# An LSTM of 1,024 steps: a scan for the low part of h, input products in blocks of 128 steps, and two-element sums

### What does this kernel compute?

```python
xW = jnp.einsum('ntd,dg->ntg', x, Wx) + b
c0 = jnp.zeros_like(h0)
def step(carry, xw_t):
    prev_h, prev_c = carry
    a = xw_t + prev_h @ Wh
    i = jax.nn.sigmoid(a[:, :Hdim])
    f = jax.nn.sigmoid(a[:, Hdim:2 * Hdim])
    o = jax.nn.sigmoid(a[:, 2 * Hdim:3 * Hdim])
    g = jnp.tanh(a[:, 3 * Hdim:])
    next_c = f * prev_c + i * g
    next_h = o * jnp.tanh(next_c)
    return ((next_h, next_c), next_h)
...
x = x + lstm_scan(x, h0, Wx, Wh, b)
```

### What does the change do?

`h_low` becomes one scan over 16 elements, four for each element of h: 1, times tanh(c), times (1 + tanh(o)) less the high part, times 2^13. For it ACT takes the cell's tanh a second time, into `low_by`, and `h_whole` makes h without the factor 2^13. Beyond the first two groups, input products are made for eight groups (128 steps, 256 columns) at a time, in 16 of every 128 steps, and ACT reads them in chunks of that size. The three parts of the inputs of f and g go into one column, so their sums have two elements in place of three. Of the matmuls of i with the high weights, one in place of two stands ahead of the wait for the low part. The multipliers of the cell's scan move to PSUM.

```diff
-        h_parts = sb("h_parts", [P, M, 2, B], F16)
-
-        sum_by = sb("sum_by", [P, N, X_PARTS])
+
+
+        low_by = sb("low_by", [P, N, 4])
+        h_all = sb("h_all", [P, 36], F16)
+
+        sum_by = sb("sum_by", [P, N, 2])
         h_ring = sb("h_ring", [P, U, M, B])
         tanh_o = sb("tanh_o", [P, M, B])
-        o_gate = sb("o_gate", [P, M, B])
         c_half = sb("c_half", [P, N])
 
-
-        scan_in = sb("scan_in", [P, N, 3, 2])
+        scan_plus = sb("scan_plus", [P, N, 3])
         out_sb = sb("out_sb", [P, LAG + T, M, B])
 
         f_bank = bank("f_ps")
...
-        f_cols, g_cols = (a[:, 0:N * X_PARTS] for a in (f_bank, g_bank))
-        f_ps, g_ps = (a.rearrange("p (m b s) -> p m s b", m=M, s=X_PARTS) for a in (f_cols, g_cols))
+        f_cols, g_cols = (a[:, 0:N * 2] for a in (f_bank, g_bank))
+        f_ps, g_ps = (a.rearrange("p (m b s) -> p m s b", m=M, s=2) for a in (f_cols, g_cols))
         i_ps, o_ps = (a[:, 0:M * B].rearrange("p (m j b) -> p m j b", m=M, j=1) for a in (i_bank, o_bank))
 
-        f_sums = f_sum_bank[:, 0:N * X_PARTS]
-        f_sum = f_sums[:, 2::X_PARTS]
-        tanh_f = f_sum_bank[:, N * X_PARTS:N * (X_PARTS + 1)]
+        f_sums = f_sum_bank[:, 0:N * 2]
+        f_sum = f_sums[:, 1::2]
+        tanh_f = f_sum_bank[:, N * 2:N * 3]
         scan_out = c_bank[:, 0:N * 3]
         cell = c_bank[:, 2:N * 3:3]
         tanh_c = tanh_c_bank[:, 0:N]
-        g_sums = tanh_c_bank[:, N:N * (1 + X_PARTS)]
-        g_sum = g_sums[:, 2::X_PARTS]
-        scan_flat = scan_in[:].rearrange("p n e s -> p (n e s)")
-        scan_by = scan_flat[:, 0::2]
-        scan_plus = scan_flat[:, 1::2]
-
-        scan_g = scan_in[:].rearrange("p n e s -> p n (e s)")[:, :, 1:4:2]
-        scan_i = scan_flat[:, 2::6]
-        scan_carry = scan_flat[:, 5::6]
+        g_sums = tanh_c_bank[:, N:N * 3]
+        g_sum = g_sums[:, 1::2]
+        scan_by = c_bank[:, N * 3:N * 6]
+        scan_i = scan_by[:, 1::3]
+
+        blocks = [(r, min(r + BLOCK, R)) for r in range(AHEAD, R, BLOCK)]
+        first_ps = xw_ps[:, 0:C * AHEAD * UB].rearrange("p (c n) -> p c n", c=C)
+
+        def chunk_ps(j, chunk):
+            first, last = blocks[j]
+            at = chunk % 2 * BLOCK * UB
+            return xw_ps[:, at:at + (last - first) * UB]
+
+
+        h_low_out = h_all[:, 0:N * 4]
+        h_minus = h_all[:, 19:19 + N * 4]
+        h_parts = h_all[:].rearrange("p (s x) -> p s x", s=2)[:, :, 3:18:4].rearrange("p s (m b) -> p s m b", m=M)
...
-            def put_beside(ps, g, u, start):
-
-                x = xw_sb[:, :, u // HALF, g, u % HALF]
-                pe.matmul(ps[:, :, 1:3], ident[:], x[:, :, 0:2], start=start, stop=False, skip_group_check=True)
-                return pe.matmul(ps[:, :, 2], ident[:], x[:, :, 2], start=False, stop=not start, skip_group_check=True)
-
-            def put_one(ps, g, u, start):
+            def put(ps, g, u, start):
+
                 for part in range(X_PARTS):
-                    mm = pe.matmul(ps, ident[:], xw_sb[:, :, u // HALF, g:g + 1, u % HALF, part], start=(start and part == 0),
+                    mm = pe.matmul(ps, ident[:], xw_sb[:, :, u // HALF, g, u % HALF, part], start=(start and part == 0),
                                    stop=(not start and part == X_PARTS - 1), skip_group_check=True)
                 return mm
 
             def low_weights(ps, g):
                 for k in range(M):
                     for m in range(M):
-                        pe.matmul(ps[:, m, 1], w_tile(w_lo, m, g, k), h_parts[:, k, 1],
+                        pe.matmul(ps[:, m, 1], w_tile(w_lo, m, g, k), h_parts[:, 1, k],
                                   start=False, stop=False, skip_group_check=True)
 
             def both_parts(ps, g):
                 for k in range(M):
                     for m in range(M):
-                        mm = pe.matmul(ps[:, m, 0:2], w_tile(w_hi, m, g, k), h_parts[:, k],
+                        mm = pe.matmul(ps[:, m, 0:2], w_tile(w_hi, m, g, k), h_parts[:, :, k],
                                        start=False, stop=(k == M - 1), skip_group_check=True)
                 return mm
 
-            def high_part(ps, w, g, halves=range(M)):
-                for k in halves:
-                    for m in range(M):
-                        pe.matmul(ps[:, m, 0], w_tile(w, m, g, k), h_parts[:, k, 1],
-                                  start=False, stop=False, skip_group_check=True)
+            def high_part(ps, w, g, first=0, last=M * M):
+                for n in range(first, last):
+                    k, m = divmod(n, M)
+                    pe.matmul(ps[:, m, 0], w_tile(w, m, g, k), h_parts[:, 1, k],
+                              start=False, stop=False, skip_group_check=True)
 
             def low_part(ps, g):
                 for k in range(M):
                     for m in range(M):
-                        mm = pe.matmul(ps[:, m, 0], w_last[:, k, [O, I].index(g), m * P:(m + 1) * P], h_parts[:, k, 0],
+                        mm = pe.matmul(ps[:, m, 0], w_last[:, k, [O, I].index(g), m * P:(m + 1) * P], h_parts[:, 0, k],
                                        start=False, stop=(k == M - 1), skip_group_check=True)
                 return mm
 
-            def input_product(chunk, k, ts, n):
+            def input_product(out, chunk, k, first, last):
                 m, g = divmod(chunk, 4)
-                return pe.matmul(xw_ps[:, chunk * n * B:(chunk + 1) * n * B], w_tile(wx_sb, m, g, k),
-                                 x_sb[:, ts, k, :], start=(k == 0), stop=(k == KD - 1))
-
-            def step(r, u, inputs):
+                return pe.matmul(out, w_tile(wx_sb, m, g, k), x_sb[:, LAG + first * U:LAG + last * U, k, :],
+                                 start=(k == 0), stop=(k == KD - 1))
+
+            def step(r, u):
 
                 t = r * U + u
                 u_next = (u + 1) % U
                 if u_next % HALF == 0:
                     pe.wait_ge(xw_cut, 2 * r + u // HALF + 2)
                 pe.wait_ge(f_sum_done, t + 1)
-                put_beside(f_ps, F, u_next, True)
+                put(f_ps[:, :, 1], F, u_next, True)
                 pe.wait_ge(g_sum_done, t + 1)
-                put_beside(g_ps, G, u_next, True)
-                if inputs:
-
-                    chunk, k = divmod(u, KD)
+                put(g_ps[:, :, 1], G, u_next, True)
+                j, n = divmod(t, BLOCK * U)
+                if n < C * KD and blocks[j:]:
+
+                    chunk, k = divmod(n, KD)
                     if t == 0:
                         pe.wait_ge(xw_whole_done, 2 * M * AHEAD)
                     elif k == 0:
-                        pe.wait_ge(xw_read, C * r + chunk)
-                    mm = input_product(chunk, k, slice((r + AHEAD) * U + LAG, (r + AHEAD + 1) * U + LAG), U)
+                        pe.wait_ge(xw_read, C * j + chunk)
+                    mm = input_product(chunk_ps(j, chunk), chunk, k, *blocks[j])
                     if k == KD - 1:
                         mm.then_inc(xw_done, 1)
                 pe.wait_ge(cell_in_done, 2 * (t + 1))
-                put_one(i_ps, I, u_next, True)
+                put(i_ps[:, :, 0], I, u_next, True)
                 pe.wait_ge(tanh_o_done, t + 1)
-                put_one(o_ps, O, u_next, True)
-                pe.wait_ge(h_hi_done, t + 1)
+                put(o_ps[:, :, 0], O, u_next, True)
+                pe.wait_ge(h_hi_done, 2 * (t + 1))
                 low_weights(f_ps, F)
                 low_weights(g_ps, G)
-                high_part(i_ps, w_hi, I, halves=range(1))
+                high_part(i_ps, w_hi, I, last=1)
                 pe.wait_ge(h_lo_done, t + 1)
                 both_parts(f_ps, F).then_inc(f_done, 1)
                 both_parts(g_ps, G).then_inc(g_done, 1)
-                high_part(i_ps, w_hi, I, halves=range(1, M))
+                high_part(i_ps, w_hi, I, first=1)
                 high_part(i_ps, w_lo, I)
                 low_part(i_ps, I).then_inc(i_done, 1)
                 high_part(o_ps, w_hi, O)
...
                 act.wait_ge(g_sum_done, t + 1)
-                act.activation(scan_g, g_sum.unsqueeze(2).to_broadcast(scan_g.shape), ACT.Tanh, scale=unscale_reg)\
+                act.activation(scan_plus[:, :, 0:2], g_sum.unsqueeze(2).to_broadcast([P, N, 2]), ACT.Tanh, scale=unscale_reg)\
                    .then_inc(tanh_g_done, 1)
...
-
-            def input_sums(n):
-
-                r, chunk = divmod(n, C)
-                act.wait_ge(xw_done, 1 + n + 1)
-                act.activation(xw_whole[:, r + AHEAD, :, chunk], xw_ps[:, chunk * UB:(chunk + 1) * UB]
-                               .rearrange("p (q n) -> p q n", q=2),
+                act.activation(low_by[:, :, 1], cell, ACT.Tanh, scale=0.5).then_inc(tanh_c_again, 1)
+
+            def input_sums(j, chunk):
+
+                first, last = blocks[j]
+                act.wait_ge(xw_done, 1 + C * j + chunk + 1)
```

(87 more changed lines are left out.)

### What did one profiled run look like?

One profiled execution on the slowest core, in us unless ns is written; L12 is line 12 of the kernel. 1 busy time (PEld: TensorE's weight loads), 2 busy tenths in 40 slices (PEclk: granted clock), 3 DMA queues, 4 the chain that ended last, 5 costly groups with the idle time before them and its releaser, 6 DMA issues.

```text
span 1885.2 us, 122051 instructions
## 1 busy us (share of the span) xinstructions
PE 1869.9 (99%) x53210; PEld 1864.4 (99%) x53210; DVE 1377.7 (73%) x9822; ACT 863.8 (46%) x5621; POOL 5.8 (0%) x8
## 2 busy tenths in 40 slices
PE   8999999999999999999999999999999999999998
PEld 8999999999999999999999999999999999999997
DVE  5777777777777777777777777777777777777776
ACT  3444444444444444444444444444444444444443
POOL 1000000000000000000000000000000000000000
DMA  2000000000000000000000000000000000000000
GB/s 92 4 4 4 4 4 4 4 4 4 4 4 4 4 4 4 4 4 4 4 27 4 4 4 5 4 4 4 4 4 15 4 4 5 4 4 4 4 14 5
DMA packets 2233, 14.11 MB, mean 7 GB/s; under 512 B 416, under 2 KB 672, under 8 KB 1568
## 3 DMA queue, kind: packets, MB, share of 16 engines
q1 hardware_dynamic: 1696, 6.30, 0.8%
HBM read 4.20 MB, written 2.10 MB: 3 GB/s over the span
## 4 chain that ended last, share of the span: by engine, by line
PE 98%; DVE 1%; issue 0%; DMA 0%; ACT 0%; POOLq 0%; SPq 0%; POOL 0%; DVEq 0%
PE xw_ps L240 25%; PE o_ps L228 12%; PE i_ps L228 11%; PE f_ps L215 7%; PE f_ps L221 6%; PE o_ps L234 6%; PE g_ps L221 6%; PE i_ps L234 6%; PE g_ps L215 6%; PE o_ps L208 4%; PE i_ps L208 3%; PE f_ps L203 2%; PE g_ps L203 2%; PE f_ps L204 1%; PE g_ps L204 1%
## 5 line engine op out<-in xcount | busy, mean ns | idle before, releaser
L240 PE MATMUL xw_ps<-x_sb,wx_sb 128*128 128x32 f32 (+1 forms) x2016 | 616.6, 401 | 6.6 <-DVE wx_sb L364 6.6
L240 PEld LDWEIGHTS xw_ps<-x_sb,wx_sb 128*128 128x128 f32 x2016 | 505.9, 312 | 6.6 <-DVE wx_sb L364 6.6
L330 ACT ACTIVATE f_sum_ps<-f_sum_ps 128x4 f32<-128x4 f32 x1024 | 161.8, 158 | 745.0 <-DVE f_sum_ps L466 745.0
L228 PE MATMUL i_ps<-h_parts,w_hi 128*128 128x2 f16 x4092 | 392.2, 165 | 0.0
L208 PEld LDWEIGHTS i_ps<-xw_sb,ident 128*128 128x128 bf16 x3072 | 372.9, 174 | 0.0
L466 DVE TENSOR_TENSOR_SCAN f_sum_ps<-sum_by,f_ps 128x12 f32<-128x12 f32 x1024 | 190.7, 186 | 209.9 <-PE f_ps L221 182.2
L215 PE MATMUL f_ps<-h_parts,w_lo 128*128 128x2 f16 x4092 | 272.5, 171 | 2.5
L228 PEld LDWEIGHTS i_ps<-h_parts,w_hi 128*128 128x128 f16 x4092 | 267.3, 104 | 0.0
L475 DVE SCALAR_TENSOR_TENSOR scan_in<-f_sum_ps,c_half 128x4 f32<-128x4 f32 x1024 | 169.8, 166 | 120.3 <-ACT f_sum_ps L330 0.2
L221 PE MATMUL f_ps<-h_parts,w_hi 128*128 128x4 f16 x4092 | 257.6, 169 | 0.0
L221 PE MATMUL g_ps<-h_parts,w_hi 128*128 128x4 f16 x4092 | 253.4, 168 | 0.0
(11 more groups left out here) (78 smaller groups left out, 4713.4 us busy)
## 6 DMA issues: line engine op xcount, KB each, us to landing
x_sb<-x_p SPq DMA_DIRECT2D x1, 1984.0 KB, 10.7
wx_sb<-w_x SPq DMA_DIRECT2D x1, 1024.0 KB, 4.9
wh_sb<-w_h SPq DMA_DIRECT2D x1, 1024.0 KB, 7.3
out_p<-out_sb SPq DMA_DIRECT2D x1, 1020.0 KB, 4.8
out_p<-out_sb SPq DMA_DIRECT2D x1, 512.0 KB, 2.7
out_p<-out_sb SPq DMA_DIRECT2D x1, 448.0 KB, 2.5
out_p<-out_sb SPq DMA_DIRECT2D x1, 68.0 KB, 1.6
x_sb<-x_p SPq DMA_DIRECT2D x1, 64.0 KB, 4.6
```

What stands on the lines that cost most here:

```text
L228: pe.matmul(ps[:, m, 0], w_tile(w, m, g, k), h_parts[:, k, 1], start=False, stop=False, skip_group_check=True)
L240: return pe.matmul(xw_ps[:, chunk * n * B:(chunk + 1) * n * B], w_tile(wx_sb, m, g, k), x_sb[:, ts, k, :], start=(k == 0), stop=(k == KD - 1))
L330: act.activation(tanh_f, f_sum, ACT.Tanh, scale=unscale_reg).then_inc(tanh_f_done, 1)
```

### What were the times without the change?

| | |
|---|---|
| time, median of 3 runs | 1889.91 us (1889.47 to 1890.95) |
| the profiled execution's own time | 1887.01 us |
| its span | 1885.2 us |
| PE busy | 1869.9 us (99%) |
| DVE busy | 1377.7 us (73%) |
| ACT busy | 863.8 us (46%) |
| scan that sums f and g, 12 elements (L466) | 186 ns, 1,024 times |
| input product's f32 matmuls (L240) | 2,016, mean 401 ns, 616.6 us busy |
| ACT reads 32 columns of them (L349) | 377 ns, 496 times |
| granted clock of PE | 1.00 |

### What did the forecast say?

The prediction took the loop through DVE, ACT and PE to hold steps without an input product, in a chain of 1,024 steps of 1.82 us. It summed 1889.9 - 31 + 22 to about 1881 us, range 1862 to 1904 us.

### Faster or slower?

Slower: a run takes 2.4% more time than it did.

| | before | after |
|---|---|---|
| time, median of 4 runs | 1890.26 us (1889.47 to 1890.95) | 1934.74 us (1934.59 to 1935.39) |
| ratio | 1 | 1.0236, 95% interval 1.0218 to 1.0254 |
| span of the profiled execution | 1885.2 us | 1932.8 us |
| step without an input product | 1.82 us | 1.787 us |
| step with one | 1.82 us, 992 times | 2.43 us, 112 times; 2.21 us, 16 times |

A forecast was written before the change was run, and what follows sets the result against it.

The forecast's parts named there:

- the 256-column product: PE in the 128 product steps: 0.10 to 0.19 us of its stream shows; 0.17 us lost per step, 22 us in all.
- weight loads hide the stream: PE's input products: up to 64 columns the weight loads hide the stream, at 0.22 us per 64-column pass.
- The rival named beforehand: 256-column stream doesn't overlap its weight loads: 0.40 us lost per product step, 51 us, about 1910 us; chance of slower 0.25.
- The gain in the other steps: Steps without an input product: 35 ns saved in each of about 895, 31 us in all.
- 27 ns at the start of `both_parts`: Release of `both_parts`: PE issues nine matmuls in place of ten, 27 ns sooner; low part ready about 0.04 us sooner.
- 8 ns from the shorter sums: Sums on DVE over 8 elements instead of 12 should save some 8 ns a step.
- The two more puts: PE in the product steps: two more puts of f and g add about 0.05 us.

### Why was the prediction wrong?

The kernel became 44.5 us slower, from 1890.26 to 1934.74 us; the forecast was about 1881 us, with 1904 us as the upper bound. The mechanism was seen, a gain in the steps without an input product and a loss in those with one. One term of the sum was mis-sized, and it turned the sign.

**The term that failed: the 256-column product.** The prediction took 0.10 to 0.19 us for the part of its stream that shows, and 0.17 us for the whole loss of a product step, 22 us in 128 steps. The time from the product's first weight load to the next matmul grew from 0.45 to 1.02 us, and the step from 1.82 to 2.43 us (2.21 us in the last block, of 192 columns): about 75 us. That is the main cause of the outcome: in these steps PE, in program order, comes to the recurrence's matmuls 0.70 us after the high part of h is ready, instead of 0.05. With the products cut to 32 columns in the same 128 steps (the rest of their columns left out), and all else as in the changed kernel, the time fell from 1934.7 to 1862.8 us; with the blocks alone put into the kernel before, it rose from 1890.3 to 1957.4 us.

**Why it was mis-sized.** An f32 product appears as two records, which the prediction called passes. In a row, such records took 0.22 us each with 64 columns, and with two columns no less. From this the prediction read that weight loads hide the stream, which holds for such a row, and then assumed that little of a stream four times as long would show. But a hidden cost is only bounded by what hides it: 64 columns in 0.22 us allow up to 3.4 ns per column in each record, and so up to 0.88 us a record and 1.76 us a product at 256 columns. The stretches measured were 0.45 us at 32 columns, 0.49 at 64, 0.60 at 128, 0.81 at 192 and 1.02 at 256: from 128 columns on, 3.3 ns per column of a product, (1.02 - 0.60)/128. Part of the stream shows already at 64 columns, where the prediction had nothing show. The rival named beforehand, no overlap with the loads, put the loss at 0.40 us per product step; the measured 0.61 us was more than that.

The Trainium skill, in FP8 and Floating Point Precision, section TensorE Precision Notes, says that true FP32 takes four passes through the PE array. The Trainium skill's page TensorE: Matmul & The Clock Gate, section Step-by-step: what each phase is for, has one column streamed in each cycle. By those two, at the granted clock of 1.00 (2.4 GHz), an estimate is 1.67 ns per column; the runs here show 3.3 for a product, and the measurement decides. Each of the product's two records by itself grew by 1.67 ns per column, from 594 to 701 ns on average between 192 and 256 columns.

**The gain in the other steps: right in size, with one term missing.** The prediction counted 35 ns in about 895 steps, 31 us: 27 ns at the start of `both_parts`, 8 ns from the shorter sums. A step fell from 1.82 to 1.787 us, 29.5 us in all. On average over the steps without a product at the end of each trace, it was 1.818 and 1.787 us. The time from the end of `h_high` to the f sum fell by 31 ns (0.634 to 0.604 us). From the start of the f sum to the next `h_high` it fell by 11 ns (1.026 to 1.015 us), as the sums took 179 ns in place of 186. But `h_high` itself took 168 ns in place of 158, which the prediction did not count, and which took this back. Of its operands only the output has a new layout, four elements apart in `h_all`; no run tried that by itself, so the reason stays open.

The 31 ns needed two parts of the change. Before, `both_parts` started 0.054 us after `h_low` ended, as long as `low_weights` takes after `h_high`, with PE's ten matmuls done 4 ns sooner. Afterwards `h_low` ends 0.069 us ahead of it, and its first load follows the ninth matmul's at once (0.027 us): now PE's order decides. So, an estimate from these rows, the matmul taken away would have gained nothing with `h_low` where it was, and the earlier `h_low` some 4 ns with ten matmuls. Neither was tried alone.

**The two more puts: 0.05 us, as said.** Puts are the matmuls that add the inputs' parts to the gates; f and g have six in place of four. The prediction gave the two more 0.05 us on PE. With 32-column products in nearly every step and the rest of the change kept, a step took 1.84 us, against 1.82 before and 1.787 without a product, and the kernel 1909.0 us. The puts took their 0.05 us on PE (from the first load of f's put to the product's first load 0.16 us instead of 0.11), of which some 0.03 us went into time that PE had to spare. So the other parts of the change gain only where few steps carry a product: they made the kernel 22.7 us faster with the wide products in both (1957.4 to 1934.7), and 18.7 us slower with narrow products in nearly every step (1890.3 to 1909.0).

**Where the saved work went.** PE was 99% busy before and 96% after, with 19 us less busy time in all, while the kernel became slower. Before the change, 992 products hid in steps that another chain held at 1.82 us. The page of that kernel puts 98% of the chain that ended last on PE; but in a step with a product, too, `low_weights` started 0.05 us after `h_high` ended, as in a step where PE visibly waits for it, and 0.03 us later than PE could have. PE's spare time in a step could not be saved up for a later one. The blocks left PE waiting in 895 steps and late in 128.

### What carries over to other kernels?

In a chain of dependent steps, work that fits into each step's spare time is free, and gathering it into fewer, larger pieces can make it visible: ask how long the spare stretch of one step is, not how much work is saved in all. When a row shows that a cost is hidden, take from it the upper bound that it gives and scale that, before assuming a smaller one. Where two inputs of a join are nearly tied, shorten both: here the earlier low part and the matmul taken away pay only together. And see what the same edit does to the next instruction of the chain: what the shorter sums brought, `h_high` took back.

### What did the runs show of the hardware?

An f32 product with 128x128 weights took PE 0.45 us at 32 columns, from its first weight load to the next matmul, and 0.49 at 64; between 128 and 256 columns it took 3.3 ns more per column (0.60, 0.81 and 1.02 us), at a granted clock of 1.00. ACT's read of such a chunk grew far less: 377 ns for 32 columns, 458 for 128 and 563 for 256. Scans on DVE over 8, 12 and 16 elements took 179, 186 to 192 and 191 ns, so eight elements in place of twelve saved 7 ns a sum. An operation on four elements, `h_high`, took 168 ns with its output four elements apart, and 158 with the output of before; no run changed that alone.
